# Pool's products of a graph attention layer wait for two signals, the root is taken from raw sums, and the values get a pitch of 288 bytes

## What was changed

Pool's products for t of the last three quarters wait until all four quarters are centred. Its products for s wait for t, and stand behind one more group of loads. ScalarE takes the root from the raw sums of squares, with 1/64 as its scale and EPS as its bias; VectorE scales the sums itself, later, and takes its first reciprocal before the first reductions for t. Only two of those reductions now stand ahead of the refinement. VectorE's two own products for s stand together ahead of the extremes' spreading, and their reductions ahead of those of Pool's. The values lie 144 float16 apart, with 130 used.

```diff
--- before.py
+++ after.py
@@ -44,7 +44,8 @@
 
 FIRST_TILES, FIRST_BANKS = 3, 2
 PART = 8
-CONSTS = 4
+VAL_PITCH = 144
+CONSTS = 5
 DVE_PARTS = [0, 1, 3, 5]
 POOL_PARTS = [2, 4, 6, 7]
 
@@ -93,8 +94,9 @@
         ident_b = sb("ident_b", [P], BF16)
         s_row = sb("s_row", [2, ROWS])
         t = sb("t", [NC])
-        val1 = sb("val1", [NC, 2 * W], F16)
-        val2 = sb("val2", [NC, 2 * W], F16)
+
+        val1 = sb("val1", [NC, VAL_PITCH], F16)
+        val2 = sb("val2", [NC, VAL_PITCH], F16)
         coef = sb("coef", [NC, 4])
         h_sum = sb("h_sum", [D])
         zero_w = sb("zero_w", [P], BF16)
@@ -127,6 +129,7 @@
         peaks = sb("peaks", [1])
         peak_diag = sb("peak_diag", [2])
         low = sb("low", [1])
+        eps = sb("eps", [1])
         ones = sb("ones", [P])
         mean = sb("mean", [NC])
         var = sb("var", [NC])
@@ -566,13 +569,16 @@
             pool.wait_ge(a_in, 16)
             prods(0)
             load(0, 1)
+
+            pool.wait_ge(centred, QUARTERS)
             prods(1)
             prods(2)
             prods(3)
             load(0, 2)
+            load(0, 3)
+            pool.wait_ge(t_ready, 1)
             prods_s(0)
             prods_s(1)
-            load(0, 3)
             load(0, 4)
 
             pool.wait_ge(one_ready, 2)
@@ -622,8 +628,8 @@
                 act.activation(prod[:, quarter[q]], h[:, quarter[q]], ACT.Square).then_inc(squared, 1)
                 act.wait_ge(squared, q + 1)
                 act.activation(h[:, quarter[q]], h[:, quarter[q]], ACT.Relu).then_inc(kept, 1)
-            act.wait_ge(var_ready, 1)
-            act.activation(std[:], var[:], ACT.Sqrt).then_inc(std_ready, 1)
+            act.wait_ge(var_read, QUARTERS)
+            act.activation(std[:], var[:], ACT.Sqrt, bias=eps[:, 0:1], scale=1.0 / D).then_inc(std_ready, 1)
             act.wait_ge(table_in, 1)
             act.activation(wide[:], ones[:, 0:1], ACT.Exp).then_inc(table_in, 1)
 
@@ -758,7 +764,7 @@
                         for q in range(SUB):
                             for c in range(PAIR):
                                 ins = pe.matmul(acc[:, bank, o:o + 2 * W], mask[:, q, k, :, c],
-                                                (val1, val2)[m][:, (v * SUB + q) * PAIR + c, :],
+                                                (val1, val2)[m][:, (v * SUB + q) * PAIR + c, 0:2 * W],
                                                 start=v == 0 and q == 0 and c == 0 and idx % PER_BANK == 0,
                                                 stop=v == SUPERS - 1 and q == SUB - 1 and c == PAIR - 1,
                                                 skip_group_check=True)
@@ -775,7 +781,7 @@
                     mask = masks[:, r, m].bitcast(F8).rearrange("p (i c) -> p i c", c=PAIR)
                     for c in range(PAIR):
                         ins = pe.matmul(acc[:, bank, o:o + 2 * W], mask[:, k * P:(k + 1) * P, c],
-                                        (val1, val2)[m][:, u * PAIR + c, :],
+                                        (val1, val2)[m][:, u * PAIR + c, 0:2 * W],
                                         start=u == 0 and c == 0 and idx % PER_BANK == 0,
                                         stop=u == UNITS - 1 and c == PAIR - 1, skip_group_check=True)
                     if u == UNITS - 1 and idx % PER_BANK == PER_BANK - 1:
@@ -862,6 +868,7 @@
             v.memset(zero_v[:], 0.0).then_inc(consts_set, 1)
             v.memset(ones[:], 1.0).then_inc(consts_set, 1)
             v.memset(low[:], LOW).then_inc(consts_set, 1)
+            v.memset(eps[:], EPS).then_inc(consts_set, 1)
             link(v.memset(seen[:], 0))
             for q in range(QUARTERS):
                 v.wait_ge(x_in[q], 16)
@@ -871,8 +878,8 @@
             for q in range(QUARTERS):
                 v.wait_ge(squared, q + 1)
                 v.tensor_reduce(var[:, quarter[q]], prod[:, quarter[q]], AX.X, ALU.add).then_inc(var_read, 1)
-            v.wait_ge(var_read, QUARTERS)
-            v.tensor_scalar(var[:], var[:], 1.0 / D, EPS, ALU.mult, ALU.add).then_inc(var_ready, 1)
+            v.wait_ge(std_ready, 1)
+            v.reciprocal(quo[:], std[:]).then_inc(var_ready, 1)
 
             def dots(raw, products, ready, q):
                 v.wait_ge(ready, q + 1)
@@ -891,15 +898,15 @@
                 v.wait_ge(own_prod_ready, q - 1)
                 return v.tensor_reduce(s_raw[:, quarter[q]], prod[:, quarter[q]], AX.X, ALU.add)
 
-            for q in range(QUARTERS - 1):
+            for q in range(2):
                 dots(t_raw, prod_t, prod_t_ready, q)
             v.wait_ge(var_ready, 1)
-            v.wait_ge(std_ready, 1)
-            link(v.reciprocal(quo[:], std[:]))
+            link(v.tensor_scalar(var[:], var[:], 1.0 / D, EPS, ALU.mult, ALU.add))
             link(times(quo[:], quo[:], var[:], 0.5))
             link(v.scalar_tensor_tensor(out=quo[:], in0=std[:], scalar=0.5, in1=quo[:], op0=ALU.mult, op1=ALU.add))
             link(v.reciprocal(rstd[:], quo[:]))
-            link(dots(t_raw, prod_t, prod_t_ready, QUARTERS - 1))
+            dots(t_raw, prod_t, prod_t_ready, 2)
+            link(dots(t_raw, prod_t, prod_t_ready, 3))
             times(t[:], t_raw[:], rstd[:]).then_inc(t_ready, 1)
             link(times(neg_t[:], t_raw[:], rstd[:], -1.0))
             v.wait_ge(t_ready, 1)
@@ -907,18 +914,18 @@
             v.tensor_reduce(ext[:, 1:2], neg_t[:], AX.X, ALU.max).then_inc(ext_ready, 1)
             v.wait_ge(a_in, 16)
             own_prod(2)
+            own_prod(3)
             v.wait_ge(ext_turned, 1)
             link(v.tensor_reduce(peaks[0:2, :], ext_psum, AX.X, ALU.max))
             v.tensor_scalar(peak_diag[0:2, :], ident[0:2, 0:2], peaks[0:2, 0:1], None, ALU.mult).then_inc(peaks_ready, 1)
-            own_prod(3)
             v.wait_ge(top_spread, 1)
             link(v.tensor_copy(top[:], top_psum))
             v.tensor_scalar(eb[:, 0:1], top[:, 0:1], -1.0, None, ALU.mult).then_inc(exp_bias, 1)
             v.tensor_scalar(eb[:, 1:2], top[:, 0:1], -LEAK, None, ALU.mult).then_inc(exp_bias, 1)
+            own_dots(2)
+            own_dots(3)
             dots(s_raw, prod, prod_s_ready, 0)
-            dots(s_raw, prod, prod_s_ready, 1)
-            own_dots(2)
-            link(own_dots(3))
+            link(dots(s_raw, prod, prod_s_ready, 1))
             link(times(s[:], s_raw[:], rstd[:]))
 
             v.tensor_copy(s_parts[:, 0], s[:]).then_inc(parts_ready, 1)
```

## The program it belongs to

```python
h = jnp.maximum((x - mean) / jnp.sqrt(var + 1e-05), 0.0)       # mean and var over the 64 columns
wh1 = h @ a[:D, :]                                             # (8192, 1), s below
wh2 = h @ a[D:, :]                                             # (8192, 1), t below
e = wh1 + wh2.T                                                # (8192, 8192)
e = jnp.where(e > 0, e, 0.2 * e)
attention = jax.nn.softmax(jnp.where(adj > 0, e, -9e15), axis=1)
out = x + jax.nn.relu(attention @ h)
```

## Where the time went without the edit

| what | value |
|---|---|
| median of 3 runs | 685.52 us (684.19 to 685.69) |
| the profiled execution's own time | 687.0 us |
| its span on the core | 685.1 us |
| TensorE matmul busy | 611.6 us (89%) |
| ScalarE busy | 569.9 us (83%) |
| VectorE busy | 554.8 us (81%) |
| Pool busy | 328.5 us (48%) |
| granted TensorE clock, mean | 0.989 |
| software queue (adjacency), bytes | 67.13 MB |

### Its profile

The page is one execution under the profiler, slowest core; times in us unless marked ns, Lnnn a source line. Parts: engine busy times, 40 slices in busy tenths (PEclk is TensorE's granted clock), DMA queues, the critical chain, the costliest instruction groups (busy, mean ns, idle before and its releaser), DMA issues.

```text
span 685.1 us, 23499 instructions
## 1 busy us (share of the span) xinstructions
PE 611.6 (89%) x10438; PEld 607.2 (89%) x10438; DVE 554.8 (81%) x915; ACT 569.9 (83%) x583; POOL 328.5 (48%) x366
## 2 busy tenths in 40 slices
PE   0129989999999999999999999999998999989993
PEld 0018989999999999999999999999998999989993
DVE  7989898888787888887788779887776687868885
ACT  4239899899897998799788998799799987799940
POOL 6859995299425553264336433364335532321002
PEclk9999999999999999999999999999999999999997
DMA  8999999999999999999999999999999999999940
GB/s 174 102 106 107 96 107 107 107 107 107 108 107 107 118 107 107 118 107 107 118 107 107 107 107 118 107 106 108 117 107 107 107 107 118 107 107 107 117 46 19
DMA packets 72264, 72.93 MB, mean 106 GB/s; under 512 B 4320, under 2 KB 70240, under 8 KB 72160
## 3 DMA queue, kind: packets, MB, share of 16 engines
q0 software_dynamic: 69632, 67.13, 104.3%
q1 hardware_dynamic: 2528, 4.26, 1.8%
HBM read 270.60 MB, written 2.10 MB: 398 GB/s over the span
## 4 chain that ended last, share of the span: by engine, by line
PE 77%; DVE 15%; ACT 4%; issue 2%; DMA 1%; POOL 0%; DVEq 0%; ACTq 0%; POOLq 0%
PE acc L777 46%; PE acc L760 15%; PE turned L723 11%; PE turned L736 4%; ACT work L666 3%; DVE seen L986 2%; DVE work L982 2%; DVE work L981 2%; DVE h L869 2%; PE turned L796 1%; DVE mean L868 1%; DVE var L873 1%; DVE t_raw L879 1%; DMA x_all<-in_x 1%; DVE big L228 1%
## 5 line engine op out<-in xcount | busy, mean ns | idle before, releaser
L666 ACT ACTIVATE work<-s_row,t 128x1024 int8<-128x1024 f32 x448 | 469.3, 1152 | 25.2 <-DVE work L982 25.0
L777 PE MATMUL acc<-val,work 128*128 128x130 f16 x6144 | 387.2, 220 | 0.3 <-ACT last L689 0.3
L777 PEld LDWEIGHTS acc<-val,work 128*128 128x128 fp8e5 x6144 | 362.9, 97 | 0.6 <-ACT last L689 0.4
L463 POOL DMA_DIRECT2D edges<-in_adj x256 | 185.0, 737 | 249.9 <-PE turned L723 182.8
L981 DVE TENSOR_TENSOR work<-turned,work 128x512 int32<-128x512 int32 x224 | 153.8, 686 | 64.1 <-PE turned L723 37.1
L986 DVE TENSOR_TENSOR seen<-turned,seen 128x512 int32<-128x512 int32 x256 | 174.6, 682 | 0.0
L982 DVE SCALAR_TENSOR_TENSOR work<-work,turned 128x512 int32<-128x512 int32 x224 | 151.4, 676 | 0.0
L723 PE MATMUL turned<-ident_b,edges 128*128 128x128 bf16 x1536 | 117.9, 220 | 37.1 <-DMA edges<-in_adj 21.7
L723 PEld LDWEIGHTS turned<-ident_b,edges 128*128 128x128 bf16 x1536 | 97.7, 114 | 39.6 <-issue 33.3
L760 PE MATMUL acc<-val,work 128*128 128x130 f16 x2048 | 132.2, 222 | 0.0
L760 PEld LDWEIGHTS acc<-val,work 128*128 128x128 fp8e5 x2048 | 124.4, 99 | 0.0
(11 more groups left out here) (116 smaller groups left out, 216.0 us busy)
## 6 DMA issues: line engine op xcount, KB each, us to landing
edges<-in_adj POOLq DMA_DIRECT2D x256, 256.0 KB, 52.2
x_all<-in_x SPq DMA_DIRECT2D x4, 512.0 KB, 5.6
out<-last SPq DMA_DIRECT2D x7, 256.0 KB, 6.1
out<-last SPq DMA_DIRECT2D x1, 160.0 KB, 2.9
out<-last SPq DMA_DIRECT2D x1, 96.0 KB, 2.1
a_b<-in_L_gnn_a SPq DMA_DIRECT2D x1, 64.0 KB, 5.8
```

What stands on the lines that cost most here:

```text
L463: pool.dma_start(edges[:, v, g], adj_rows[:, b, g * PAIR:(g + 1) * PAIR, v * SCOLS:(v + 1) * SCOLS]).then_inc(pair_in[v][g], 16)
L666: ins = act.activation(side[:, :, c], s_row[:, b % 2], ACT.Sign, bias=t[:, chunk:chunk + 1], scale=1.0)
L777: ins = pe.matmul(acc[:, bank, o:o + 2 * W], mask[:, k * P:(k + 1) * P, c], (val1, val2)[m][:, u * PAIR + c, :], start=u == 0 and c == 0 a ...
```

## Forecast, written ahead of the run

The opening's end and the walk's pace set the time: t some 7 us earlier, s 2 to 5, the pitch little, with loads capping both parts at about 6 us, perhaps 9. Forecast 681.5 us, range 677.0 to 685.0.

## Timing with the edit

The kernel needs nearly the same time, 0.45% less.

The changed kernel takes 682.4 us (median of 7 runs, 682.02 to 683.33) against 685.65 us before (median of 7): the ratio is 0.9955, 95% interval 0.9944 to 0.9967, so 2.3 to 3.8 us less. The forecast was 681.5 us. The two profiled executions, 687.0 and 682.4 us, lie further apart than the medians, so rows from the end of the walk show over 1 us more than the medians do.

A forecast was written before the change was run, and what follows sets the result against it.

The forecast's parts named there:

- VectorE is held up by Pool's products in the opening, and the waits free it: Opening: with Pool's products behind the last centring, VectorE's centring and refinement shorten, so t comes some 7 us earlier.
- Part is given back where Pool's products for s meet VectorE's own: Opening, near 28 us: VectorE stands still 2 to 5 us, so s comes only 2 to 5 us earlier.
- The pitch gives little: Walk's 8192 matmuls: up to 30 us saved on TensorE at the transposes' pace, but little by itself since loads cap it.
- the 30 us that the pace of the transposes would have given: Walk: most TensorE could save if matmuls went from 58.7 ns each to the transposes' 55 ns.
- The loads can't follow, so both parts are capped: Walk's end: loads land 62.8 to 71.2 us after issue, needed after 67; about 6 us left, perhaps 9, for both parts.
- The way to slower: Pool's pair blocks both VectorE products and later loads leave a queue gap never made up: 688 us; slower given 0.07.

## Review

### Why the forecast was right, and where its terms were off

**The main cause.** The changed kernel is about 3 us faster (682.4 against 685.65 us, ratio 0.9955) because it uses up the room that the loads of the adjacency left, and no more. Before, the last load landed at 663.4 us and was used 4 us later, at 667.48; after, it landed at 662.7 and was used at 662.76. What used the room up were two gains: s ends 1.6 us earlier, and the matmuls are faster. With the opening alone changed the kernel took 683.76 us (ratio to before 0.9983, interval 0.9964 to 1.0003, so it can't be told from no effect by its time), with the pitch alone 683.6 us (0.9976, 0.9963 to 0.9989). That the loads hold the rest back is shown by two more kernels. With every load behind the first block halved and all compute work kept, the changed kernel fell to 676.08 us; with the values put back to 260 bytes as well it took 684.11. So the pitch is worth about 8 us where no load is waited for, and about 2 where loads are.

**VectorE is held up by Pool's products in the opening, and the waits free it.** Right, and sized well. The last centring fell from 6.37 to 1.22 us, the step of the refinement from 2.25 to 0.23, and t came 7.9 us earlier where 7 were forecast. The Trainium skill, page "SBUF — State Buffer", section "Who interferes with whom", says that a VectorE instruction with two SBUF inputs contends with a Pool instruction that reads SBUF, and that a reduction never does. The trace agrees: one product and the last centring were held for 5.4 and 5.2 us, while four reductions beside Pool's products took 4.59 us, 1.15 each.

**Part is given back where Pool's products for s meet VectorE's own.** Right in kind, mis-sized. A stand of 2 to 5 us and an s 2 to 5 us earlier were forecast; VectorE's two products took 7.75 in place of 2.4 us, a stand of 5.3, and s came 1.6 us earlier. Another 0.68 us went into VectorE's idle time before it copies the spread extremes, which its second product had covered before. When Pool's pair was put behind one more group of loads and VectorE's exponent biases, VectorE's products took 2.35 us and s came another 3.9 us earlier.

**The pitch gives little.** In the kernel's time it did, 1.6 us by the ratio of the kernel with the pitch alone, since the loads held. As a statement on TensorE this step failed. A unit of the last block went from 2.32 to 2.26 us, an earlier one from 2.29 to 2.26, and the two kernels with halved loads put the whole at about 8 us. That is still well short of the 30 us that the pace of the transposes would have given: the matmuls went from 58.7 to about 57 ns each, not to 55.

**The loads can't follow, so both parts are capped.** Right in kind, but the forecast's working does not come out. It set landings of 62.8 to 71.2 us after issue against a need after 67 us and took 6 us of room from that, perhaps 9; these figures alone leave at most 4.2 us, and none for the slowest. The need lay later. In the trace before, the first transfer of the last group was issued at 590.6 us and used at 660.53, 69.9 us later, the last one issued at 592.7 and used at 667.48, 74.8 us later. The room was 4 us at the last load. The walk's last transposes moved by 4.7 us in the profiled runs (667.48 to 662.76), that room and the 0.7 us by which the load came earlier, and then stood on the landing. An opening shorter by a further 3.9 us gave nothing that the times show: 681.98 us, ratio 0.9956, with the last transposes at 662.80.

**The number.** 681.5 us lies 0.9 us from the measured 682.4, and that is in part luck. The opening gave less than the 2 to 5 us forecast and the pitch more than the little it was given, and the two misses offset each other.

**The way to slower.** The forecast had seen 688 us as possible if Pool's pair blocked both of VectorE's products and the later loads left a gap. Pool's pair held the first of the two, 6.61 us, and the second took 1.21; the earlier t more than paid for it. The next loads of the first block were issued 1.6 us earlier (54.66 against 56.25 us), not later, and between 66 and 72 us the queue moved 93 GB/s in place of 78. No loss came of it.

### What to carry to other kernels

Where an issued transfer lands about as late as its buffer is needed again, work won on the compute engines goes into waiting for transfers; compare the landing of the last transfer with the start of its user (here 663.4 against 667.48 us, 4 us of room) before putting a price on any other gain. A stand of VectorE beside Pool goes to whichever contending instruction meets Pool's, even one of 2x2 elements, so a product of Pool's has to be moved to where VectorE only reduces, not merely later. Two gains that each show half of the sum can hide that one of them is worth much more once the common bound is lifted, as the pitch was here with about 8 us in place of 2.

### What the runs showed of the hardware

- The matmuls with 130 float16 columns take less time when the chunks of values start 288 bytes apart than 260: a unit of 32 matmuls and 8 transposes takes 2.26 us against 2.29 to 2.32. It is the same with whole and with halved loads. Only these two pitches were tried, so what it is about 288 (its start addresses or the distance itself) stays open, and so does why 260 costs more in the last two blocks, where the masks are read in another order.
- A VectorE product can be held though its record starts first. VectorE's own product began at 27.44 us and Pool's pair at 28.26, and VectorE's took 6.61 us; a 2x2 product that began at 30.06, 1.1 us ahead of Pool's pair, took 5.79. In both, Pool was at the end of a row of load issues and its product waited for nothing. With Pool held by a semaphore until VectorE's biases were written, its pair began 1.2 us after the same 2x2 product had ended, and that product took 0.42 us. The Trainium skill, page "SBUF — State Buffer", section "Who interferes with whom", says that the order of issue decides which of the two blocks. The starts on record would have VectorE go first in both cases, and it was held. Whether these starts show the order of issue is not shown, so which one issued first stays open.
- In the changed kernel 105 to 112 GB/s were written between 64 and 580 us, nearly all of it by the loads, which write one byte for four read. With half of the columns a load landed 3.7 to 7.8 us after its issue between 300 and 580 us; whole ones took 62.8 to 71.2 us between 500 and 640 us before the change.
